# First layer's experts: the product of gates and second biases moved in between the first items, one exponential for all token tiles, gate columns read in place

### What does this kernel compute?

```python
def _L0_ffn_ref(x, ws1, bs1, ws2, bs2, We1, Be1, We2, Be2, Wr, br):
    E, K = 31, 3
    shared = _gelu(x @ ws1 + bs1) @ ws2 + bs2
    aff = jax.nn.softmax(x @ Wr + br, axis=-1)
    vals, idx = jax.lax.top_k(aff, K)
    gates = jnp.sum(jax.nn.one_hot(idx, E, dtype=x.dtype) * vals[..., None], axis=-2)
    gates_e = jnp.moveaxis(gates, -1, 0)
    def step(acc, p):
        W1, B1, W2, B2, g = p
        h = _gelu(x @ W1 + B1)
        return (acc + g[..., None] * (h @ W2 + B2), None)
    routed, _ = jax.lax.scan(step, jnp.zeros_like(x), (We1, Be1, We2, Be2, gates_e))
    return shared + routed + x
...
x = x + _L0_xattn_ref(_layernorm(x), ...)
x = x + _L0_ffn_ref(_layernorm(x), ...)
x = x + _L1_xattn_ref(_layernorm(x), ...)
x = x + _L1_ffn_ref(_layernorm(x), ...)
```

### What was edited?

TensorE's transposes of the gates go behind the outputs of the fourth half of an item (n = 3), and the product with the biases behind the eighth (n = 7). ScalarE copies the transposed gates behind its fifth GELU (n = 4), and VectorE adds the product to `res` behind its tenth addition (n = 9). The eight exponentials, which subtracted the row maximum as their bias and summed their outputs, become one over all tiles; VectorE now subtracts the maximum before it and takes the sums after it. `res` starts as `x_nat + xn`, computed by VectorE while the exponential runs. GpSimd's copies of the gate columns go away, and VectorE reads the columns in `gates`.

```diff
@@ GpSimd
             pool.wait_ge(S["gates_ready"], 1)
-            for i in range(items0 // 4):
-                for k in range(4):
-                    pool.wait_ge(S["y_read"], 2 * (4 * i + k) + 4)
-                    pool.tensor_copy(gcol[:, k, :], gates[:, :, bass.ds(4 * i + k, 1)].rearrange("p t a -> p (t a)"))\
-                        .then_inc(S["gcol_ready"], 1)
@@ TensorE
             item_weights(0, 0)
             hidden(0, 0, 0)
-            pe.wait_ge(S["gates_ready"], 1)
-            for t in range(TT):
-                last = pe.transpose(ps[0:32, 5 + t // 4, (t % 4) * P:(t % 4 + 1) * P], gates[:, t, :], ident[:, :])
-            last.then_inc(S["gt_ready"], 1)
-            pe.wait_ge(S["gt_copied"], 1)
-            for t in range(TT):
-                last = pe.matmul(ps[:, 6 + t // 4, (t % 4) * P:(t % 4 + 1) * P], gatesT[:, t * P:(t + 1) * P],
-                                 b2_rows[:, :], start=True, stop=True)
-            last.then_inc(S["b2_ready"], 1)
+            def gate_rows():
+                pe.wait_ge(S["gates_ready"], 1)
+                for t in range(TT):
+                    last = pe.transpose(ps[0:32, 5 + t // 4, (t % 4) * P:(t % 4 + 1) * P], gates[:, t, :], ident[:, :])
+                last.then_inc(S["gt_ready"], 1)
+            def bias_term():
+                pe.wait_ge(S["gt_copied"], 1)
+                for t in range(TT):
+                    last = pe.matmul(ps[:, 6 + t // 4, (t % 4) * P:(t % 4 + 1) * P], gatesT[:, t * P:(t + 1) * P],
+                                     b2_rows[:, :], start=True, stop=True)
+                last.then_inc(S["b2_ready"], 1)
...
                         outputs(n, half, k)
+                        if n == 3:
+                            gate_rows()
+                        if n == 7:
+                            bias_term()
@@ ScalarE
             act.wait_ge(S["lg_ready"], 1)
-            for t in range(TT):
-                act.activation(lg2[:, t, 0:experts0], lg[:, t, 0:experts0], ACT.Exp, bias=small[:, 24 + t:25 + t],
-                               accum_out=small[:, 32 + t:33 + t]).then_inc(S["e_ready"], 1)
-            act.wait_ge(S["gt_ready"], 1)
-            act.copy(gatesT[:, :], ps[0:32, 5:7, :].rearrange("p b n -> p (b n)")).then_inc(S["gt_copied"], 1)
+            act.activation(lg2[:, :, 0:experts0], lg[:, :, 0:experts0], ACT.Exp).then_inc(S["e_ready"], 1)
+            def copy_gate_rows():
+                act.wait_ge(S["gt_ready"], 1)
+                act.copy(gatesT[:, :], ps[0:32, 5:7, :].rearrange("p b n -> p (b n)")).then_inc(S["gt_copied"], 1)
...
                         act.activation(hid[half], ps[:, half, :], ACT.Gelu, bias=b1s[:, k:k + 1]).then_inc(S["h_done"], 1)
+                        if n == 4:
+                            copy_gate_rows()
@@ VectorE
             link(dve.tensor_tensor(x_nat[:, :, :], banks2(2), res[:, :, :], ALU.add))
+            dve.sem_inc(S["y_read"], 10)
             layernorm(x_nat)
...
-            dve.tensor_reduce(small[:, 24:32], lg[:, :, 0:E], AX.X, ALU.max, negate=True).then_inc(S["lg_ready"], 1)
-            dve.wait_ge(S["e_ready"], TT)
+            link(dve.tensor_reduce(small[:, 24:32], lg[:, :, 0:E], AX.X, ALU.max))
+            dve.tensor_tensor(lg[:, :, 0:E], lg[:, :, 0:E],
+                              small[:, 24:32].rearrange("p (t a) -> p t a", a=1).to_broadcast([P, TT, E]), ALU.subtract)\
+               .then_inc(S["lg_ready"], 1)
+            dve.tensor_tensor(res[:, :, :], x_nat[:, :, :], xn[:, :, :], ALU.add).then_inc(S["res1_ready"], 1)
+            dve.wait_ge(S["e_ready"], 1)
+            link(dve.tensor_reduce(small[:, 32:40], lg2[:, :, 0:E], AX.X, ALU.add))
             link(dve.reciprocal(small[:, 40:48], small[:, 32:40]))
...
             dve.tensor_tensor(gates[:, :, 0:E], lg[:, :, 0:E], lg2[:, :, 0:E], ALU.subtract).then_inc(S["gates_ready"], 1)
-            dve.wait_ge(S["b2_ready"], 1)
-            link(dve.tensor_tensor(res[:, :, :], banks2(6), x_nat[:, :, :], ALU.add))
-            dve.tensor_tensor(res[:, :, :], res[:, :, :], xn[:, :, :], ALU.add).then_inc(S["res1_ready"], 1)
+            dve.wait_ge(S["gates_ready"], 1)
             dve.wait_ge(S["res1_ready"], 1)
-            dve.sem_inc(S["y_read"], 10)
             def add_items(i):
                 for k in range(4):
-                    dve.wait_ge(S["gcol_ready"], 4 * i + k + 1)
...
-                                                            scalar=gcol[:, k, tt:tt + 1], in1=res[:, tt, :],
+                                                            scalar=gates[:, tt, 4 * i + k:4 * i + k + 1], in1=res[:, tt, :],
                                                             op0=ALU.mult, op1=ALU.add)
                         last.then_inc(S["y_read"], 1)
+                        if n == 9:
+                            dve.wait_ge(S["b2_ready"], 1)
+                            dve.wait_ge(S["y_read"], n + 11)
+                            link(dve.tensor_tensor(res[:, :, :], banks2(6), res[:, :, :], ALU.add))
```

More of the change, by code:

```diff
@@ L213, in build_program @@
         gatesT = acc_sb[0:32, :]
-        gcol = sb("gcol", [P, 4, TT])
         b1s = sb("b1s", [P, 4])
@@ L285, in build_program @@
         attn_ready rl_ready lg_ready e_ready gates_ready gt_ready gt_copied b2_ready h_ready h_done y_ready
-        y_read gcol_ready ew_ready ew_staged sim_ready sim_copied nmax_ready p_ready pt_ready pt_copied hq_ready
+        y_read ew_ready ew_staged sim_ready sim_copied nmax_ready p_ready pt_ready pt_copied hq_ready
         hq_read rc_ready mrow_ready gmax_ready bexp_ready bsum_ready batt_ready hc_ready wf_ready f_ready
```

### Where does the old version spend its time?

How to read it: one execution, slowest core, us unless ns; L and a number is a source line. 1 busy time by engine, 2 the same in 40 slices (tenths; PEclk the granted TensorE clock), 3 DMA queues, 4 the chain that set the end, 5 groups by cost and what they waited for, 6 DMA issues and landing times.

```text
span 1781.9 us, 27189 instructions
## 1 busy us (share of the span) xinstructions
PE 1682.7 (94%) x9704; PEld 705.5 (40%) x9705; DVE 1291.0 (72%) x1782; ACT 1127.1 (63%) x2270; POOL 65.5 (4%) x267
## 2 busy tenths in 40 slices
PE   4799999999999999999999999999699899999785
PEld 2432222222222222222222222322367667777685
DVE  5988888888888888888888888685256656666632
ACT  3577777777777777777777777678534355555232
POOL 1000000000000000000000000000000000000011
PEclk7999999999999999999999999999789999999798
DMA  3141120211202102022020120003111500001342
GB/s 109 32 45 14 18 25 5 27 18 14 25 4 29 19 11 25 8 25 24 6 25 12 21 26 4 4 3 107 38 27 39 146 25 1 1 1 36 108 136 77
DMA packets 65576, 58.83 MB, mean 33 GB/s; under 512 B 13209, under 2 KB 61801, under 8 KB 63833
## 3 DMA queue, kind: packets, MB, share of 16 engines
q1 hardware_dynamic: 63779, 55.67, 16.1%
q0 software_dynamic: 512, 1.05, 0.2%
q10 hardware_dynamic: 1152, 0.39, 0.2%
HBM read 31.22 MB, written 6.30 MB: 21 GB/s over the span
## 4 chain that ended last, share of the span: by engine, by line
PE 85%; issue 6%; DVE 5%; ACT 2%; DMA 1%; POOL 1%; SPq 0%; POOLq 0%; ACTq 0%; DVEq 0%
PE ps L737 23%; PE ps L730 21%; PE ps L656 19%; PE ps L897 5%; PE ps L878 5%; PE ps L840 3%; PE ps L817 3%; PE ps L886 2%; ACT probs L1154 1%; DVE step_max L1352 1%; PE ps L672 1%; POOL xs_sorted L590 0%; PE ps L759 0%; DMA ident<-diagonal 0%; ACT probs L1221 0%
## 5 line engine op out<-in xcount | busy, mean ns | idle before, releaser
L1352 DVE TENSOR_REDUCE step_max<-ps 128x2 f32<-128x1024 f32 (+1 forms) x832 | 962.9, 1200 | 209.3 <-PE ps L656 209.3
L1154 ACT ACTIVATE probs<-ps 128x512 f32<-128x512 f32 x1632 | 842.2, 606 | 282.1 <-PE ps L730 281.9
L656 PE MATMUL ps<-kbufs,qbufs 75*128 75x512 bf16 (+1 forms) x1664 | 491.2, 376 | 18.2 <-DVE step_max L1352 10.5
L730 PE MATMUL ps<-qbufs,kbufs 78*128 78x512 bf16 x1632 | 498.6, 382 | 3.3 <-ACT probs L1154 1.4
L737 PE MATMUL ps<-probs,v 128*9 128x512 f32 x3264 | 435.2, 595 | 0.0
L730 PEld LDWEIGHTS ps<-qbufs,kbufs 78*128 78x128 bf16 x1632 | 123.8, 96 | 533.3 <-ACT probs L1154 426.0
L656 PEld LDWEIGHTS ps<-kbufs,qbufs 75*128 75x128 bf16 x1664 | 161.6, 98 | 174.9 <-issue 17.6
L1552 DVE COPY probs<-ps 128x512 f32<-128x512 f32 (+1 forms) x104 | 69.7, 671 | 86.0 <-PE ps L886 85.8
L737 PEld LDWEIGHTS ps<-probs,v 128*9 128x9 f32 x3264 | 49.4, 88 | 168.1 <-ACT probs L1154 143.6
L1209 ACT COPY k_parts<-ps 128x512 f32<-128x512 f32 (+1 forms) x104 | 59.1, 569 | 86.1 <-PE ps L878 85.8
L897 PE MATMUL ps<-kbufs,probs 128*128 128x128 f32 (+1 forms) x816 | 109.0, 277 | 0.1
(11 more groups left out here) (261 smaller groups left out, 760.2 us busy)
## 6 DMA issues: line engine op xcount, KB each, us to landing
kbufs<-k_parts SPq DMA_DIRECT2D x45, 306.0 KB
kbufs<-in_L_ffn_We_dram SPq DMA_DIRECT2D x62, 64.0 KB, 1.9
xs_sorted<-zeros SPq DMA_DIRECT2D x1, 2496.0 KB, 17.1
kbufs<-in_ctx_dram SPq DMA_DIRECT2D x2, 1152.0 KB
qbufs<-q_parts SPq DMA_DIRECT2D x96, 24.0 KB
k_parts<-xs_sorted SPq DMA_DIRECT2D x9, 256.0 KB, 3.1
kbufs<-in_ctx_dram SPq DMA_DIRECT2D x2, 1024.0 KB, 9.9
v<-L_ffn_routed_gate_w_dram SPq DMA_DIRECT2D x16, 128.0 KB, 2.5
```

What stands on the lines that cost most here:

```text
L656: last = pe.matmul(ps[:, 3 + t, 0:w], qbuf[n % 3][0:ROW_SHIFT, t * P:(t + 1) * P], kbuf[h % 3][0:ROW_SHIFT, s * BANK:s * BANK + w], start= ...
L730: pe.matmul(ps[:, bank_of(place), :], kbuf[(n // 2) % 3][0:ROWS, t * P:(t + 1) * P], qbuf[n % 3][0:ROWS, :], start=True, stop=True).then_i ...
L1154: act.activation(probs[:, u % SLOTS, :], ps[:, bank_of(place), :], ACT.Exp, scale=SCALE)\
L1352: dve.tensor_reduce(step_max[:, n % 2, 2 * pair:2 * pair + 2, s], ps[:, 3 + 2 * pair:5 + 2 * pair, 0:w], AX.X, ALU.max)\
```

### How long did it take before?

| what | value |
|---|---|
| median of 3 runs | 1784.37 us (1780.79 to 1784.44) |
| the profiled execution's own time | 1783.7 us |
| its span in the profile | 1781.9 us |
| TensorE (PE) busy, of the span | 1682.7 us, 94% |
| VectorE (DVE) busy, of the span | 1291.0 us, 72% |
| ScalarE (ACT) busy, of the span | 1127.1 us, 63% |
| chain that ended last, by engine | PE 85%, issue 6%, DVE 5%, ACT 2% |
| chain, expert products L840 and L817 | 3% each |

### What was predicted before the run?

TensorE was taken as the bound once the items run, busy all 60 us of the steady window. First outputs 12.8 us earlier less 2.8 us for transposes and bias product gave 10 us net: 1774.4 us, range 1770.5 to 1779.5.

### What happened to the run time?

Faster: a run takes 0.53% less time than it did.

The kernel after took 1773.98 us, the median of 5 runs (1772.32 to 1778.81), against 1784.19 us (1780.79 to 1784.44, 5 runs) for the kernel before. The ratio is 0.9947, with a 95% interval of 0.9936 to 0.9958: faster by about 9.5 us (7.5 to 11.4).

A forecast was written before the change was run, and what follows sets the result against it.

The forecast's parts named there:

- The step of 12.8 us: First item: first outputs no longer wait for gates and their transposed copy, starting near 1287.7 and not 1300.48, 12.8 us earlier.
- The step of 2.8 us: Gate transposes and bias product stay on TensorE's path, at the full clock for half their old time: 2.8 us lost.
- the uncertain term: TensorE's clock, 0.50 around the first outputs: each half more run before it rises costs 2.4 us, one fewer gives that back.
- The prediction's price for the clock: On TensorE, a half takes 4.11 us at the 0.50 clock and not 1.74, so each costs 2.4 us more.
- the forecast of 10 us: Net gain for the whole kernel: 12.8 us from earlier first outputs less 2.8 us for transposes and bias product.
- the chain to the first outputs: Ahead of the first outputs: only maximum's subtraction, one exponential, table load and first GELU remain; TensorE meanwhile runs the second hidden product (2.06).
- The strongest way to a slower time: TensorE's clock stays low for seven halves more than before, costing 16.6 us and ending near 1791 us; slower had chance 0.03.

### Why was the prediction right?

The prediction was 1774.4 us (1770.5 to 1779.5), from a gain of 12.8 us at the first outputs less 2.8 us for the work put back between the items. Measured were 1773.98 us against 1784.19, ratio 0.9947 (0.9936 to 0.9958).

**The main cause is the place of the product of gates and second biases.** With the transposes, their copy and the product put back ahead of the first outputs, and all the rest of the change kept, the kernel took 1785.67 us, a ratio of 1.0005 (0.9991 to 1.0018) to the kernel before: the gain was gone. The part of the trace that holds the change, from the addition that makes `x_nat` ahead of the router to the layernorm behind the experts ("the stretch"), took 143.14 us before, 131.39 after, and 140.65 with the product put back. TensorE works through its queue in order, so these operations, which need the gates, had held up outputs that need only a GELU. Between the items they cost about their own duration, as the gates have long been ready by then: the trace shows no wait ahead of either.

**The step of 12.8 us was right.** It said that the first outputs would start near 1287.7 us of the span, where they had started at 1300.48; they started at 1287.57. From the addition ahead of the router they came at 16.06 us and not 28.65, 12.6 us earlier.

**The step of 2.8 us was right, a little small.** It was the price of the transposes and the product between the items, at the full clock. These are the outputs of the third, fifth and ninth halves, before and after:

```profile
1306.53 1.05 PE L840 MATMUL ps<-kbufs,probs 128*128 128x128 f32 x8
...
1310.04 1.05 PE L840 MATMUL ps<-kbufs,probs 128*128 128x128 f32 x8
...
1317.04 1.05 PE L840 MATMUL ps<-kbufs,probs 128*128 128x128 f32 x8
```

```profile
1291.44 1.07 PE L834 MATMUL ps<-kbufs,probs 128*128 128x128 f32 x8
...
1295.83 1.05 PE L834 MATMUL ps<-kbufs,probs 128*128 128x128 f32 x8
...
1305.01 1.05 PE L834 MATMUL ps<-kbufs,probs 128*128 128x128 f32 x8
```

The lead over the kernel before is 15.1 us at the third half. It falls to 14.2 behind the transposes and to 12.0 behind the product: 3.1 us in all. The two records are 1.04 and 2.05 us, about half of what they took at the lower clock.

**The clock was left out of the sum as the uncertain term, and it gave 2.2 us.** Before, the granted clock stayed at 0.50, that is 1.2 GHz, until about 1305.6 us; after, TensorE was at work from 1278 us with no wait longer than 0.40 us, and the clock was up at about 1288.1. So all but the start of the first outputs ran at 2.4 GHz, and the lead grew from 12.9 us at the first outputs to 15.1 at the third half. The sum is then 12.6 + 2.2 - 3.1 = 11.7, and the stretch became 11.75 us shorter.

The Trainium skill says in "TensorE: Matmul & The Clock Gate", section "Part 1: The HAM clock gate (the "warmup" mystery)", that "the default state is throttled, and activity releases the throttle". The traces agree in the direction and show a lag: in the kernel after the clock was still at 0.50 through some 10 us of work with no wait longer than 0.40 us, and in the kernel before with three extra products that nobody reads ahead of its wait for the gates it stood at 1.00 through waits of 1.26 and 1.09 us and fell only afterwards.

The prediction's price for the clock was too high: it took 4.11 us for a half at the low clock, the sum of two records that overlap. By the starts of its outputs such a half took 3.54 us (1300.48 to 1304.02), so that it costs 1.8 us more than at the full clock and not 2.4.

**That the forecast of 10 us came so near the measured time is in part luck.** The sum left out the 2.2 us of the clock, and the stage gained 11.75 us; the times show about 9.5 (7.5 to 11.4). In the two traces the part behind the experts took 369.4 us after and 366.9 before, which takes 2.5 us back. That is within its scatter: 367 to 370 us in seven traces, in no order that goes with the change.

**The single exponential was worth more than the prediction let it be.** The prediction took it only as part of the chain to the first outputs. With eight exponentials put back the kernel took 1778.41 us, a ratio of 0.9969 (0.9956 to 0.9981). The stretch was 4.15 us longer, 1.55 of it ahead of the first outputs and 2.60 behind them, because TensorE's wait grew from 0.40 to 1.95 us and the clock came up 7 us later. One product that nobody reads, put into this wait, brought the clock up as early as in the kernel after and the stretch from 135.54 down to 132.65 us. So part of the gain of the single exponential rests on the new order, too: with the product ahead of the outputs, everything but the order was worth 2.5 us of the stretch, and nothing in the times.

The cost of the eight is mostly fixed: each took 0.30 us for 31 elements per partition, and the single one 0.41 us for 248. The Trainium skill's page "ScalarE: Activation LUTs", section "What ACT_TABLE_LOAD costs", gives about 280 ns and 0.833 ns for each element for an activation whose bias is a pointer to one value per partition, an estimate of 306 ns for 31 elements. The trace of the kernel before agrees, with 304 ns in the median (303 to 321).

**That the gate columns read in place gain nothing was right.** With GpSimd's copies back the kernel took 1775.46 us (ratio 0.9942, 0.9926 to 0.9959); VectorE waited 21.5 us for them, and TensorE 0.2.

**One step was off without harm.** The gates were expected about as early as before; from the sum that makes the logits (L1411 before, L1412 after) they were ready 0.66 us earlier, as the sums over the exponentials and the addition of `x_nat` and `xn`, now ahead of them, took less than the single exponential saved.

**The strongest way to a slower time did not come.** It had the clock low for seven halves more. The trace shows the opposite. The wait of 1.95 us with eight exponentials shows that the worry was about the right thing: there the clock rose only behind the second half's outputs, and the stretch lost 2.6 us by it.

### What carries over to other kernels?

In an in-order queue, look for work whose operands come late and whose result is needed late, standing ahead of work that could start: here moving it back by a few items, with the rest of the change in place, made the stage 9.3 us shorter (140.65 to 131.39), and removing 21 us of waits on an engine that is not the bound gave nothing. Where TensorE's clock is still low, price a wait with the clock that it costs behind it: 1.55 us of longer wait cost 4.15 here. A run with one part of a change undone is needed to tell its parts apart, since a part can be worth little in the old order and several us in the new one.

### What did the runs show of the hardware that was not expected?

In the kernel after, and in the same kernel with eight exponentials put back, TensorE does the same work up to about 1287 us and then waits 0.40 or 1.95 us ahead of the next products; the clock came up at 16.6 or at 23.6 us from the start of the stretch. A product of 128x512 in that wait put it back to 16.8. And a clock that has come up can be lost soon: with three filler products, which nobody reads, in the kernel before, it rose at about 1286.9 us, was at 1.00 while TensorE worked 0.74 and 0.91 us of two windows of 2 us, and fell to 0.50 at about 1293.7 us although TensorE had been busy all the time since 1292; it was up again at about 1300.5. The three fillers shortened the stretch by 2.96 us and the kernel by nothing that its times resolve (1782.95 us, ratio 0.9993, 0.9979 to 1.0006). A filler is therefore worth little if waits follow it.
